# Gated attention and mixture of experts on one core: steps of the shared part moved between slots, and the first block's up projection issued ahead of the last shared down product

### Which function is being tuned?

```
x = x + tanh(g_xattn) * xattn(layernorm(x), ctx_512, W_k, b_k, ln_gamma, ln_beta)
h = layernorm(x)
logits = h @ router_w                        # 1024 x 8
top_logits, top_indices = top_k(logits, 2)
scores = softmax(top_logits)
for each row r and each of its two experts e:
    g, u = split(h[r] @ w1[e])               # 256 -> 2 x 512
    combined[r] += scores[r, e] * ((silu(g) * u) @ w2[e])
shared = (silu(h @ w_gate) * (h @ w_up)) @ w_down
out = x + tanh(g_ffn) * (combined + shared)
```

### Which lines change?

On ScalarE, the high halves of expert 1 move from after slot 11 to after slot 12, so behind the silu of slot 12; the squares of expert 2 and the high halves of expert 2 move later by one or two slots. On TensorE, `table` moves from slot 15 to 16 and the sums of squares of experts 2 and 3 from slots 16 and 21 to 18 and 22. On VectorE, some steps run ahead of a slot's own work instead of behind the slot before (`steps_before`), and several move by one or two slots. Block 0's up projection (`up_side` twice) runs on TensorE ahead of the last shared down product, with its silu and its product (`mult`) beside it; the transpose for block 1 runs between them. Inside the block loop `norm` of a late expert is issued between the two sides of the up projection instead of ahead of both. The functions `up_side`, `trans_a`, `down`, `expert_of`, `mult` and `silu` are otherwise only moved.

```diff
-        TABLE_SLOT = 15
+        TABLE_SLOT = 16
         BLOCK_SLOTS = (20, 22)
+        FIRST_BLOCK_SLOT = 23
-        NORM_SLOTS = (6, 10, 16, 21)
+        NORM_SLOTS = (6, 10, 18, 22)
...
 # VectorE
+            steps_before = {
+                9: [lambda: low1_of(0, 0)],
+                10: [lambda: low1_of(0, 1), lambda: low2_of(0)],
+                11: [starts, slots],
+                20: [lambda: low1_of(2, 0), lambda: low1_of(2, 1)],
+                21: [lambda: low2_of(2)],
+                22: [lambda: x_low(0, 0)],
+                23: [lambda: scale_of(3)],
+            }
             steps_after = {
...
-                9: [lambda: low1_of(0, 0)],
-                10: [lambda: low1_of(0, 1), scores],
-                11: [lambda: low2_of(0), starts, slots, lambda: scale_of(1)],
+                10: [scores],
+                11: [lambda: scale_of(1)],
                 12: [places],
                 13: [score_parts, loads, load_parts],
-                14: [lambda: low1_of(1, 0)],
-                15: [lambda: low1_of(1, 1)],
-                16: [lambda: low2_of(1), block_experts],
-                17: [slot_rows, lambda: scale_of(2)],
-                18: [lambda: low1_of(2, 0)],
-                19: [lambda: low1_of(2, 1)],
-                20: [lambda: low2_of(2)],
-                21: [lambda: x_low(0, 0)],
-                22: [lambda: scale_of(3)],
-                23: [lambda: x_low(1, 1), lambda: low1_of(3, 0)],
+                15: [lambda: low1_of(1, 0)],
+                16: [lambda: low1_of(1, 1)],
+                17: [slot_rows, block_experts],
+                18: [lambda: low2_of(1), lambda: scale_of(2)],
             }
...
             for s, (kind, hf, c) in enumerate(SLOTS):
+                for step in steps_before.get(s, ()):
+                    step()
                 if kind == "up":
                     shared_product(hf, c, n_up)
                     n_up += 1
                 else:
+                    if s == FIRST_BLOCK_SLOT:
+                        settle()
+                        e_first = expert_of(0)
+                        mult(0, e_first)
+                        x_low(1, 1)
...
             settle()
-            for i in range(NB):
+            y_factor(0, e_first)
+            low1_of(EARLY - 1, 0)
+            for i in range(1, NB):
                 e = expert_of(i)
...
-                if i == 0:
+                if i == 1:
                     low1_of(EARLY - 1, 1)
-                if i == 1:
                     low2_of(EARLY - 1)
...
 # ScalarE
             steps_after = {
...
-                11: [lambda: high1_of(1, 0), lambda: high1_of(1, 1)],
+                12: [lambda: high1_of(1, 0), lambda: high1_of(1, 1)],
                 13: [lambda: high2_of(1)],
-                14: [lambda: square1(2, 0)],
-                15: [lambda: square1(2, 1)],
-                16: [lambda: square2(2)],
-                17: [lambda: high1_of(2, 0)],
-                18: [lambda: high1_of(2, 1)],
-                19: [lambda: high2_of(2)],
-                20: [lambda: square1(3, 0), lambda: square1(3, 1)],
-                21: [lambda: x_high(0, 0), lambda: square2(3)],
-                22: [lambda: high1_of(3, 0)],
-                23: [lambda: x_high(1, 1), lambda: high1_of(3, 1), lambda: high2_of(3)],
+                15: [lambda: square1(2, 0)],
+                16: [lambda: square1(2, 1)],
+                17: [lambda: square2(2)],
+                19: [lambda: high1_of(2, 0), lambda: high1_of(2, 1), lambda: high2_of(2)],
+                20: [lambda: square1(3, 0)],
+                21: [lambda: x_high(0, 0), lambda: square1(3, 1), lambda: square2(3)],
+                22: [lambda: silu(0, expert_of(0)), lambda: x_high(1, 1)],
+                23: [lambda: high1_of(3, 0), lambda: high1_of(3, 1), lambda: high2_of(3)],
             }
...
-            se.wait_ge(rows_ready, 1)
-            for i in range(NB):
+            square1(EARLY, 0)
+            for i in range(1, NB):
...
 # TensorE
                 if s == BLOCK_SLOTS[1]:
+                    e_down = expert_of(0)
+                    up_side(0, 0, e_down, 0)
+                    up_side(0, 0, e_down, 1)
                     trans_x(1, 1, 16)
+                    e_up = expert_of(1)
...
             pe.wait_ge(scale_ready, EARLY)
-            e_up = expert_of(0)
-            for i in range(NB):
-                if i:
-                    if i + 1 < NB:
-                        trans_x(i + 1, (i + 1) % 3, 16 * ((i + 1) // 3 + 1))
-                    trans_a(i - 1)
+            for i in range(1, NB):
+                if i + 1 < NB:
+                    trans_x(i + 1, (i + 1) % 3, 16 * ((i + 1) // 3 + 1))
+                trans_a(i - 1)
+                up_side(i, i % 3, e_up, 0)
                 if late(i, 2) is not None:
                     norm(late(i, 2))
-                up(i, i % 3, e_up)
+                up_side(i, i % 3, e_up, 1)
                 e_next = expert_of(i + 1) if i + 1 < NB else None
-                if i == 0:
+                if i == 1:
                     pe.wait_ge(sum_ready, NT)
-                else:
-                    down(i - 1, e_down)
+                down(i - 1, e_down)
```

More of the change, by code:

```diff
@@ L702, in _, with mult, expert_of @@
                 8: [top_two, pick],
-                9: [lambda: low1_of(0, 0)],
-                10: [lambda: low1_of(0, 1), scores],
-                11: [lambda: low2_of(0), starts, slots, lambda: scale_of(1)],
+                10: [scores],
+                11: [lambda: scale_of(1)],
                 12: [places],
                 13: [score_parts, loads, load_parts],
-                14: [lambda: low1_of(1, 0)],
-                15: [lambda: low1_of(1, 1)],
-                16: [lambda: low2_of(1), block_experts],
-                17: [slot_rows, lambda: scale_of(2)],
-                18: [lambda: low1_of(2, 0)],
-                19: [lambda: low1_of(2, 1)],
-                20: [lambda: low2_of(2)],
-                21: [lambda: x_low(0, 0)],
-                22: [lambda: scale_of(3)],
-                23: [lambda: x_low(1, 1), lambda: low1_of(3, 0)],
-            }
+                15: [lambda: low1_of(1, 0)],
+                16: [lambda: low1_of(1, 1)],
+                17: [slot_rows, block_experts],
+                18: [lambda: low2_of(1), lambda: scale_of(2)],
+            }
+            def mult(i, e):
+                dve.wait_ge(silu_ready, i + 1)
+                dve.wait_ge(up_done, i + 1)
+                dve.scalar_tensor_tensor(act[:, :], bank[2][:, :], act_e[:, bass.ds(e, 1)], sg, ALU.mult, ALU.mult).then_inc(act_ready, 1)
+            def expert_of(i):
+                return dve.value_load(bexpi[0:1, i:i + 1], min_val=0, max_val=E - 1)
             n_up = n_down = 0
             for s, (kind, hf, c) in enumerate(SLOTS):
+                for step in steps_before.get(s, ()):
+                    step()
                 if kind == "up":
@@ L730, in _ @@
                     step()
[L732 to L738, removed]
             def y_factor(i, e):
@@ L755, in _ @@
             settle()
-            for i in range(NB):
+            y_factor(0, e_first)
+            low1_of(EARLY - 1, 0)
+            for i in range(1, NB):
                 e = expert_of(i)
-                if i:
-                    if i + 1 < NB:
-                        x_low(i + 1, (i + 1) % 3)
-                    a_low(i - 1)
-                if i == 0:
+                if i + 1 < NB:
+                    x_low(i + 1, (i + 1) % 3)
+                a_low(i - 1)
+                if i == 1:
                     low1_of(EARLY - 1, 1)
-                if i == 1:
                     low2_of(EARLY - 1)
@@ L774, in _ @@
                 y_factor(i, e)
-                if i:
-                    y_sum(i - 1)
+                y_sum(i - 1)
             a_low(NB - 1)
@@ L883, in score_exponential, with expert_of, silu @@
                 se.activation(edlt[:, :], dlt[:, :], ACT.Exp).then_inc(edlt_ready, 1)
+            def expert_of(i):
+                return se.value_load(bexpi[0:1, i:i + 1], min_val=0, max_val=E - 1)
+            def silu(i, e):
+                se.wait_ge(gate_done, i + 1)
+                se.activation(sg, bank[0][:, :], ACT.Silu, scale=silu_e[:, bass.ds(e, 1)]).then_inc(silu_ready, 1)
             steps_after = {
@@ L916, in _ @@
                     step()
[L918 to L923, removed]
             def a_high(i):
@@ L932, in y_high @@
                 se.activation(yhi[i % 3], bank[Y_BANK[i % 3]][:, 0:D], ACT.Copy, scale=y_f[:, i, 0:1]).then_inc(yhi_ready, 1)
-            se.wait_ge(rows_ready, 1)
-            for i in range(NB):
+            square1(EARLY, 0)
+            for i in range(1, NB):
                 e = expert_of(i)
[L937 to L940, removed]
+                if i + 1 < NB:
+                    x_high(i + 1, (i + 1) % 3)
+                a_high(i - 1)
                 silu(i, e)
@@ L947, in _ @@
                     high2_of(late(i, 3))
```

(49 more changed lines are left out.)

### What does the profiler show before the change?

How to read it: one execution, slowest core, us unless ns; L and a number is a source line. 1 busy time by engine, 2 the same in 40 slices (tenths; PEclk the granted TensorE clock), 3 DMA queues, 4 the chain that set the end, 5 groups by cost and what they waited for, 6 DMA issues and landing times.

```text
span 246.7 us, 4099 instructions
## 1 busy us (share of the span) xinstructions
PE 217.2 (88%) x1202; PEld 133.2 (54%) x1202; DVE 164.0 (66%) x477; ACT 133.7 (54%) x236; POOL 69.5 (28%) x66
## 2 busy tenths in 40 slices
PE   7985999999999567989988999989989999999930
PEld 2652344647984223458845655556656676666620
DVE  1789899956667496784386677778787855555420
ACT  2348578266910952183556786868767444444320
POOL 5000000000000000051014464774646655653322
PEclk9999599999999977999999999999999999999996
DMA  6999120020016102418055337476232243242221
GB/s 162 417 420 429 69 85 0 1 88 0 1 23 242 78 0 89 166 53 282 9 225 154 49 64 254 90 215 146 46 66 44 45 69 60 47 70 39 28 36 21
DMA packets 9094, 27.02 MB, mean 110 GB/s; under 512 B 1234, under 2 KB 4434, under 8 KB 7666
## 3 DMA queue, kind: packets, MB, share of 16 engines
q1 hardware_dynamic: 4512, 20.47, 22.3%
q0 software_dynamic: 4416, 6.03, 14.5%
q10 hardware_dynamic: 146, 0.27, 0.5%
HBM read 21.39 MB, written 5.37 MB: 109 GB/s over the span
## 4 chain that ended last, share of the span: by engine, by line
PE 60%; DVE 20%; DMA 6%; ACT 6%; issue 5%; POOLq 1%; DVEq 0%; ACTq 0%
PE bank L1151 19%; PE bank L1118 11%; PE bank L1173 7%; DMA out_rows<-early,rows 6%; PE bank L1163 3%; PE bank L1176 3%; PE bank L1102 2%; PE bank L964 2%; PE bank L1103 2%; PE bank L1104 2%; DVE wsl L517 2%; DVE early L577 2%; PE bank L1033 1%; PE bank L1072 1%; DVE mid L474 1%
## 5 line engine op out<-in xcount | busy, mean ns | idle before, releaser
L341 POOL DMA_INDIRECT mid<-h_rows,rows x23 | 29.8, 1297 | 122.8 <-DVE rows L676 101.4
L1151 PE MATMUL bank<-w1h,mid 128*128 x184 | 58.5, 379 | 0.0
L360 POOL DMA_INDIRECT out_rows<-early,rows x23 | 36.1, 1570 | 49.2 <-DVE early L752 43.2
L1151 PE MATMUL bank<-w1l,mid 128*128 x92 | 34.9, 379 | 0.0
L795 ACT ACTIVATE w1h<-stage,wscale 128x1024 f16<-128x1024 f32 x16 | 18.0, 1139 | 22.8 <-DVE wscale L406 22.8
L1118 PE MATMUL bank<-wd_sb,early 128*128 128x256 f32 x128 | 29.1, 382 | 0.8 <-DVE early L577 0.8
L1102 PE MATMUL bank<-hTh,wsh 128*128 128x512 f16 x64 | 25.5, 399 | 4.1 <-DVE early L577 3.3
L1151 PEld LDWEIGHTS bank<-w1h,mid 128*128 128x128 f16 x184 | 18.1, 98 | 18.9
L932 ACT ACTIVATE early<-bank,y_f 128x256 f32<-128x256 f32 x23 | 10.9, 474 | 30.4 <-PE bank L1176 30.4
L1118 PEld LDWEIGHTS bank<-wd_sb,early 128*128 128x128 f32 x128 | 23.9, 190 | 4.4 <-DVE early L577 1.3
L1103 PE MATMUL bank<-hTl,wsh 128*128 128x512 f16 x64 | 25.4, 396 | 0.0
(11 more groups left out here) (187 smaller groups left out, 351.1 us busy)
## 6 DMA issues: line engine op xcount, KB each, us to landing
stage<-in_w SPq DMA_DIRECT2D x8, 1024.0 KB, 4.8
stage<-in_w SPq DMA_DIRECT2D x8, 512.0 KB, 4.0
xT_sb<-in_xT SPq DMA_DIRECT2D x2, 512.0 KB, 6.4
x_sb<-in_x SPq DMA_DIRECT2D x2, 512.0 KB, 7.1
w1l<-in_wg SPq DMA_DIRECT2D x1, 1024.0 KB, 9.6
w1l<-in_wu SPq DMA_DIRECT2D x1, 1024.0 KB, 11.5
wd_sb<-in_wd SPq DMA_DIRECT2D x1, 1024.0 KB, 19.3
h_rows<-xT_sb SPq DMA_DIRECT2D x2, 512.0 KB, 2.6
```

Source lines behind the costliest of these rows:

```text
L341: pool.indirect_dma_start(out=xg[b % 3], out_offset=None, in_=h_dram, in_offset=bass.IndirectOffsetOnAxis(ap=rows[:, b:b + 1], axis=0)).th ...
L360: pool.indirect_dma_start(out=out, out_offset=bass.IndirectOffsetOnAxis(ap=rows[:, b:b + 1], axis=0), in_=ysb[b % 3], in_offset=None, comp ...
L1151: last = pe.matmul(bank[(0, 2)[side]][:, :], x_[s][:, k * P:(k + 1) * P], w_[:, bass.ds(e, 1), k, side * F:(side + 1) * F].rearrange("p a ...
```

### How fast was the old version?

| | |
|---|---|
| time, median of 3 runs | 247.73 us (246.23 to 250.28) |
| profiled execution: its own time | 248.39 us |
| profiled execution: span | 246.7 us |
| TensorE busy | 217.2 us (88%) |
| TensorE granted clock, mean | 0.964 |
| VectorE busy | 164.0 us (66%) |
| ScalarE busy | 133.7 us (54%) |
| GpSimd busy | 69.5 us (28%) |
| chain that ended last, by engine | TensorE 60%, VectorE 20%, DMA 6%, ScalarE 6%, issue 5% |

### What was predicted before the run?

The prediction took TensorE, kept waiting, to set the pace where the change acts; 9 + 1.1 + 1.5 - 0.5, about 11 us, gave 236.7 us from 247.7 us, range 233 to 241.5 us.

### What happened to the run time?

The kernel now needs 4.2% less time.

The changed kernel took 237.16 us (median of 4 runs, 235.24 to 238.90); the kernel before, run beside it, 248.88 us (246.23 to 250.28). The ratio is 0.9575, with a 95% interval of 0.9434 to 0.9715: faster. The profiled execution took 238.90 us (span 237.2 us), against 248.39 us (246.7 us) before. Six executions of the changed kernel are on record and they fall into two groups: 235.24, 235.44 and 236.60 us (the lower level), and 238.63, 238.89 and 238.90 us (the upper level). The median of 237.16 us lies between the groups, and no execution took it. The profiled one is at the upper level, so its block loop and its end are compared further down with a profiled execution of a variant at the lower level.

A forecast was written before the change was run, and what follows sets the result against it.

The forecast's parts named there:

- the 9 us counted: Second half's up slots: 6.98 us of idle time removed, about 3 us of clock regained, 1 us lost; about 9 us net.
- the 1 us that was counted for them together: Block loop and kernel end: 1.5 us gained by issuing late experts' sums of squares later, perhaps 0.5 us taken back by scatters.
- Waits in the up slots: Second half's up slots: TensorE's three waits, 3.00, 2.17 and 1.81 us, together 6.98 us idle, each addressed by the change.
- The 1 us that was set aside for new waits: Second half's up slots: VectorE, busy 22.90 us against about 23 us TensorE then needs, causes 1 us of new waiting.
- Low clock: Second half's up slots, granted clock 0.89 of full: 3.5 us lost, about 3 us expected back once TensorE's waits go.
- the 3.00 us wait: TensorE's 3.00 us for slot 12's product, late behind expert 1's high halves on ScalarE; putting the silu first addresses it.
- The table: Up slots: TensorE waits 2.17 us ahead of the table for VectorE's loads; running the table one slot later addresses it.
- The norm: Up slots: TensorE waits 1.81 us ahead of expert 2's norm for ScalarE's squares; running it two slots later addresses it.
- The seam to the blocks: Before the blocks: TensorE's 1.15 us wait for block 0's product is covered by the last shared down product; 1.1 us counted.
- The norm inside the loop: Block loop: 0.95 us wait ahead of a late expert's norm, some 3.5 us over four experts; 1.5 us counted as gained.
- The scatters: Block loop's end: scatters run one after another, follow an earlier start, but take back perhaps 0.5 us.

### Why was the prediction right in its total and wrong in some steps?

The main cause of the measured outcome is the up slots of the shared expert's second half. TensorE's idle time there is gone, and with it the low clock behind it: the eight slots and what lies between them took 33.24 us before and 21.53 us after, 11.71 us less. That is more than the whole difference of the profiled executions (9.5 us), because in the profiled execution the block loop and the end of the kernel gave some back.

- The sum was 11 us, from 247.7 to 236.7 us; measured were 248.88 and 237.16 us, 11.7 us by the medians, and about 10.6 us by the ratio of 0.9575. The total held partly by luck, because two misses cancel: the up slots gave 2.7 us more than the 9 us counted, and the loop and its end less than the 1 us that was counted for them together. The closeness to 236.7 us is luck too, since the changed kernel's executions took 235.24 to 236.60 us or 238.63 to 238.90 us and the median lies between.
- Waits in the up slots. The prediction named three: 3.00 us for a product, 2.17 us ahead of the table (the matmuls that build the list of rows), 1.81 us ahead of a norm (the sum of squares of an expert's weights). All went. A fourth of 0.82 us, ahead of the first down product, had not been counted; it went as well, and one of 0.27 us came within the down products. The 1 us that was set aside for new waits was not lost. VectorE was busy 19.46 of 23.00 us there and kept up.
- Low clock. 3 us were counted. The stage fell by 11.71 us, the four waits were 7.80 us, so 3.9 us were matmuls at low clock and what else lies between them. From 86 to 89 us, behind the 3.00 us wait, the granted clock was 0.53, near the lower of its two levels (1.2 of 2.4 GHz), and the 128x512 matmuls followed each other at 0.43 us instead of 0.215 us:

```profile
86.00:89.00 3.00, 3.00 (x9) 1.09 (x8) 2.93 (x5) 2.11 (x4) 0.00 (x0) 0.53 0.00 0
```

But the low clock of this slot cost no time. In a second execution of the same up slots (from a kernel whose only edit is in the block loop) the clock stayed full behind a wait of 2.99 us, and TensorE then waited 3.69 us ahead of the table instead of 2.17 us. In both the table started 17.4 us behind the first up matmul, since VectorE's loads set that time. There the whole stage took 32.85 us instead of 33.24 us, 9.32 us of it in the four waits. So waits and low clock may not be priced one by one and added: where a later wait follows, full speed only makes that wait longer.
- Why the 3.00 us wait went. The prediction said: since the silu of slot 12 comes ahead of expert 1's high halves on ScalarE. That step failed as the sole reason. With the high halves put back ahead of the silu, in the changed kernel, the time was 236.31 us against 237.16 us, the up slots took 21.99 us against 21.53 us, and no wait came back at that slot. VectorE's steps ahead of the slots bring expert 1's scale about 4 us earlier, and that is enough. ScalarE's move alone, in the kernel before, is enough as well: it brought the first down product 3.5 us forward, VectorE's early steps alone 4.8 us. ScalarE's queue before the change:

```profile
80.69 2.19 ACT L795 ACTIVATE w1h<-stage,wscale 128x1024 f16<-128x1024 f32 x2 [11.94 <-DVE wscale L406]
82.90 1.28 ACT L913 ACT_TABLE_LOAD   x1
84.19 0.69 ACT L913 ACTIVATE sg<-bank,up_f 128x512 f32<-128x512 f32 x1
```

The Trainium skill, "PSUM — Partial Sum Buffer", section "Engine vs sequencer instructions", states that the queues of ScalarE and VectorE are strictly first in, first out; the trace agrees, since ScalarE sat idle for 11.94 us ahead of the high halves while the silu behind them had its operands from about 77.5 us on.
- The table. The prediction put the end of its 2.17 us wait down to the table's later slot. In part that step failed, for the same late silu had held the table too. The table needs VectorE's loads, and VectorE ends them 7.1 us after it starts the product of slot 12, in all five kernels of this table:

| kernel | product of slot 12 starts, us | loads end, us | table starts, us | TensorE's wait ahead of it, us |
|---|---|---|---|---|
| before | 84.91 | 92.02 | 92.16 | 2.17 |
| before, VectorE's early steps alone | 81.76 | 88.86 | 89.01 | 2.90 |
| before, ScalarE's move alone | 81.38 | 88.47 | 88.61 | 3.46 |
| changed, high halves ahead of the silu | 80.60 | 87.70 | 87.85 | 0.30 |
| changed | 78.03 | 85.14 | 87.47 | 0 |

On VectorE, the product of slot 12 and the last step of the loads, before the change and after it:

```profile
84.91 0.75 DVE L577 SCALAR_TENSOR_TENSOR early<-bank,up_f,sg 128x512 f32<-128x512 f32 x1 [3.31 <-ACT sg L913]
...
90.58 1.44 DVE L651 TENSOR_TENSOR xT_sb<-xT_sb,parts 128x368 f16<-128x368 f16 x3
```

```profile
78.03 0.75 DVE L578 SCALAR_TENSOR_TENSOR early<-bank,up_f,sg 128x512 f32<-128x512 f32 x1 [0.65 <-ACT sg L928]
...
83.70 1.44 DVE L652 TENSOR_TENSOR xT_sb<-xT_sb,parts 128x368 f16<-128x368 f16 x3
```

In the changed kernel TensorE went from slot 15 to slot 16 at 84.88 us, and the loads ended at 85.14 us. With the table still behind slot 15, TensorE would have waited about 0.4 us there: an estimate from these two times and the 0.14 us that lie between loads and table in the rows where it waited; no run had it so. The orders of VectorE and ScalarE together thus account for most of what this wait lost, by that estimate. The later slot did the same with VectorE's order alone, where 0.30 us were left. ScalarE's move and the later slot stand in for each other.
- The norm. Its 1.81 us wait was there unchanged with either single move in the kernel before, since the last of the squares follows the silu of the very slot behind which the norm stood. With the squares moved by one slot and the norm by two the wait went, as predicted; these two moves were not run by themselves.
- The seam to the blocks. 1.1 us were counted, by covering TensorE's wait for block 0's product; the stage from the down products to that product's transpose fell by 0.87 us. But the low parts of expert 3 now stand ahead of block 1's product, and TensorE waits 1.08 us for that one. The wait moved by one block.
- The norm inside the loop. 1.5 us were counted for issuing it between the two sides of the up projection, and none came: this step failed. With the norm ahead of both sides again, TensorE's stretch in the loop was 112.2 us, as in the changed kernel at the same level, and the lower executions took 235.15 to 235.52 us, beside 235.24 and 235.44 us. TensorE met VectorE's products or the gathered rows instead: 5.0 us of those waits with the norm between the sides, 2.4 us and 2.2 us ahead of the norm with it first.
- The scatters. The prediction let them take back 0.5 us. In the profiled execution, at the upper level, they took back 2.28 us at the end and 0.9 us in the loop; at the lower level they took back nothing (TensorE's stretch 111.35 us and 2.5 us to the last scatter, against 111.23 and 2.85 us before), so this term was too small for half of the executions and too large for the others. With the scatters of even and odd blocks adding into two tensors, on two chains (which leaves half of the combined sum out of the output), the time was 234.08 us (233.81 to 234.34), below both levels, and the same edit in the kernel before gave nothing clear (ratio 0.997, interval 0.9917 to 1.0022). In the profiled execution of the changed kernel the first scatter took 5.54 us to land, the fourth 5.85 us and the sixth 6.83 us; none took over 4.2 us before.

The chain of waits of the changed kernel, in order of time (start, us, what), shows them:

```profile
120.45 5.54 DMA out_rows<-early,rows
...
131.30 3.89 DMA out_rows<-early,rows
...
135.99 5.85 DMA out_rows<-early,rows
...
142.64 4.59 DMA out_rows<-early,rows
...
148.02 6.83 DMA out_rows<-early,rows
```

Each of these scatters is followed by the next 0.8 us after its landing, the gathers stand in the same queue behind the scatters, and TensorE waits for the rows (0.87 us at 139.62 us, 1.23 us at 155.75 us). In the variant with the high halves put back, at the lower of the kernel's two levels, the first scatter was late too, but the fourth and the sixth landed in time, and the last one started 2.5 us behind TensorE instead of 5.1 us. The Trainium skill, "DMA: Bandwidth & Descriptors", section "Rules for kernel authors", says that an accumulating DMA may share its bytes with no other write until its semaphore has come, so the wait between scatters into the same rows can't simply go. Nothing run here tests that; the two chains used two tensors.

Why the scatters land late is open. The weight loads of 117.82 and 119.02 us are in flight beside the first, those of 133.35 and 139.64 us beside the fourth, that of 149.14 us beside the sixth. That these loads delay them is argued from the times and not shown. In the variant with the high halves put back the loads went out at nearly the same times (133.80, 140.05 and 149.55 us), and yet the fourth scatter, issued at 137.48 us, and the sixth, at 146.70 us, were not late, so a load in flight is not enough by itself.

### What carries over to other kernels?

Where in-order engines wait for each other in a ring, look for the first link that came late and not for the engine named at the wait: here a late scale on VectorE held ScalarE's queue, and that held TensorE at two places, directly (3.00 us) and through VectorE's next steps (2.17 us). Curing one link brings the next one up, so price a set of moves as a set: of the up slots' 33.2 us the single moves took 3.4 us (ScalarE's) and 5.6 us (VectorE's), each stage counted from its own first matmul, and the whole set 11.7 us. And price what runs behind the engine that is sped up, since a serial chain of transfers with a period close to the loop's (4.47 against 4.55 us per block) has next to no slack, 0.08 us a block, to make up for a late landing.

### What did the runs show of the hardware that had not been expected?

- A wait does not cost the clock by its length alone. In one execution of the same up slots the 128x512 matmul behind a wait of 3.00 us took 0.61 us, in another, behind 2.99 us, 0.39 us. Behind 3.00 us and again behind 2.17 us the granted clock was low in the kernel before (0.69 from 85 to 95 us), and behind 3.46 us with ScalarE's move alone (0.76 from 85 to 92 us); behind 2.90 us with VectorE's early steps alone it stayed at 1.00. The same sixteen 128x92 matmuls of the table took 1.36 us in the two former and 0.83 us in the latter. The two stretches, first with ScalarE's move alone, then with VectorE's early steps alone, in the columns us; PE, PEld, DVE, ACT, POOL busy; PEclk; DMA share; GB/s:

```profile
85.00:92.00 7.00, 3.54 (x23) 2.04 (x23) 6.79 (x15) 2.57 (x5) 0.00 (x0) 0.76 0.00 0
```

```profile
85.00:92.00 7.00, 4.10 (x33) 2.07 (x31) 6.79 (x16) 2.01 (x5) 0.00 (x0) 1.00 0.00 0
```

- One kernel can have two levels of time without a difference in clock that would explain them: 235.24 us at a clock of 0.980 and 238.90 us at 0.979. With the chain of scatters split in two, the four executions lay within 0.53 us. That the chain makes the levels is likely from this, but four executions do not show it.
